# Rounding copies ahead of negated maxima, and the cross output product in another bank, in the slots of two attention passes

**Profiler page.** One profiled execution on the slowest core, in us unless ns is written; L12 is line 12 of the kernel. 1 busy time (PEld: TensorE's weight loads), 2 busy tenths in 40 slices (PEclk: granted clock), 3 DMA queues, 4 the chain that ended last, 5 costly groups with the idle time before them and its releaser, 6 DMA issues.

```text
span 626.4 us, 14025 instructions
## 1 busy us (share of the span) xinstructions
PE 529.5 (85%) x5226; PEld 288.9 (46%) x5226; DVE 454.5 (73%) x1017; ACT 332.5 (53%) x572; POOL 215.0 (34%) x333
## 2 busy tenths in 40 slices
PE   2587878699999999999988887778999987989884
PEld 0254454223333333333334555543443466878773
DVE  4466656778899898998945577837667757958586
ACT  2165646358778778777766466550111163427761
POOL 6113211701111331331231415062344274766342
PEclk9889989779999999999999799998999997979798
DMA  5448541030001101021002123044755600001001
GB/s 152 108 120 231 140 119 50 2 102 2 2 2 53 29 25 52 2 54 52 2 2 70 40 66 103 3 136 138 257 172 178 222 0 2 2 17 35 2 18 50
DMA packets 44542, 44.04 MB, mean 70 GB/s; under 512 B 6902, under 2 KB 35318, under 8 KB 44342
## 3 DMA queue, kind: packets, MB, share of 16 engines
q1 hardware_dynamic: 42460, 42.01, 23.0%
q10 hardware_dynamic: 2016, 1.15, 0.7%
HBM read 25.18 MB, written 1.18 MB: 42 GB/s over the span
## 4 chain that ended last, share of the span: by engine, by line
PE 58%; DVE 12%; ACT 9%; issue 8%; DMA 7%; POOL 4%; ACTq 1%; SPq 1%; DVEq 0%; POOLq 0%
PE banks L1159 12%; PE banks L1139 7%; PE banks L1078 5%; PE banks L552 5%; PE banks L1752 4%; PE banks L462 4%; ACT probs L699 4%; PE banks L535 3%; DMA past_mem<-gates 2%; DMA shared<-neg_T 2%; PE banks L1170 2%; DVE rec_negmax L1388 1%; DVE left L412 1%; DVE shared L1866 1%; PE banks L1118 1%
## 5 line engine op out<-in xcount | busy, mean ns | idle before, releaser
L1388 DVE TENSOR_REDUCE rec_negmax<-banks 128x2 bf16<-128x512 f32 x256 | 165.7, 688 | 25.9 <-PE banks L1078 21.2
L1281 ACT ACTIVATE probs<-banks 128x1024 f32<-128x1024 f32 x128 | 130.9, 1024 | 52.0 <-PE banks L1139 51.1
L843 DVE TENSOR_REDUCE negmax<-banks 128x8 bf16<-128x1024 f32 x64 | 78.2, 1222 | 53.7 <-PE banks L510 53.7
L1078 PE MATMUL banks<-shared 62*128 62x512 bf16 x256 | 97.8, 401 | 4.2 <-DVE rec_negmax L1388 3.9
L1139 PE MATMUL banks<-shared 64*128 64x256 bf16 x512 | 97.3, 279 | 1.4 <-DMA shared<-rec_neg_T 1.4
L1159 PE MATMUL banks<-probs,past_mem 128*32 128x256 f32 x1024 | 83.2, 397 | 1.3 <-ACT o_T L1288 1.3
L699 ACT ACTIVATE probs<-banks 128x1024 f32<-128x1024 f32 x64 | 65.4, 1022 | 32.3 <-PE banks L535 32.1
L1752 PE MATMUL banks<-shared,w_r 128*128 128x512 f32 x128 | 61.2, 617 | 5.0 <-DVE shared L1866 5.0
L1139 PEld LDWEIGHTS banks<-shared 64*128 64x128 bf16 x512 | 29.9, 94 | 72.1 <-issue 65.6
L552 PE MATMUL banks<-probs,shared 128*32 128x128 f32 x1024 | 43.1, 288 | 14.6 <-ACT probs L699 14.4
L1866 DVE TENSOR_TENSOR shared<-past_mem,out_T 128x512 f32<-128x512 f32 x64 | 42.9, 694 | 15.2 <-DMA past_mem<-gates 14.1
(11 more groups left out here) (248 smaller groups left out, 983.3 us busy)
## 6 DMA issues: line engine op xcount, KB each, us to landing
past_mem<-gates SPq DMA_DIRECT2D x64, 256.0 KB, 5.1
shared<-qk_parts SPq DMA_DIRECT2D x90, 128.0 KB, 2.5
shared<-past_mem SPq DMA_DIRECT2D x30, 128.0 KB, 2.4
xk_T<-in_x_T SPq DMA_DIRECT2D x4, 256.0 KB, 3.3
w_r<-in_w_r SPq DMA_DIRECT2D x1, 1024.0 KB, 6.1
shared<-rec_neg_T SPq DMA_DIRECT2D x64, 2.0 KB
xk_T<-in_ctx_T SPq DMA_DIRECT2D x4, 256.0 KB, 3.4
past_mem<-in_ctx_T SPq DMA_DIRECT2D x8, 128.0 KB, 2.2
```

The costliest lines, as they stand in the source:

```text
L843: nc.vector.tensor_reduce(c.negmax[:, i % 2, :].rearrange("p (r j) -> p r j", r=2)[:, :, 4 * half:4 * half + 4], c.max_pair.rearrange("p ( ...
L1078: self.nc.tensor.matmul(c.max_banks[r], c.QT[64 * r:64 * r + 62, g % 2, j, off:off + P], c.rKT[64 * r:64 * r + 62, j, :], start=True, stop ...
L1281: nc.scalar.activation(c.probs[:, i % 4, :], c.score_pairs[i % 2], ACT.Exp, scale=HEAD_SCALE)\
L1388: self.nc.vector.tensor_reduce(out, c.max_banks[r].rearrange("p (a t) -> p a t", a=NP_PAST), AX_X, ALU.max, negate=True).then_inc(s["rec_m ...
```

**Old kernel.**

| | before |
|---|---|
| median of 3 runs | 627.39 us |
| the profiled execution's own time | 628.19 us |
| its span in the trace | 626.4 us |
| PE busy | 529.5 us (85%) |
| DVE busy | 454.5 us (73%) |
| ACT busy | 332.5 us (53%) |
| POOL busy | 215.0 us (34%) |
| PE share of the chain that ended last | 58% |
| DVE, ACT, DMA shares of that chain | 12%, 9%, 7% |

**Computes.**

```python
# self attention (first), and cross attention (second), per block of 128 tokens
q, k, v = x @ Wq + bq, x @ Wk + bk, x @ Wv + bv     # k, v of ctx in cross
attn = softmax(q @ k.T * SCALE)                      # 16 heads, 128 x 128
out  = merge_heads(attn @ v) @ Wo + bo
# cross: local softmax + a windowed softmax over blocks; the kernel folds both into one, with a factor 2.0
x = layernorm(x + attention(x))
...
# between the two: a recursive attention on past states and a gate; after them a mixture of experts, and layer two
```

**Patch.** In the self and the cross pass ACT's window work (rounding a projection, copying an output) comes before the copy of the negated maxima and its DMA instead of after them. In the cross pass the output product of block t-4 goes to bank 0 instead of bank 7, and PE issues it after the turning of the normalised block t-3 and before the value projection, instead of before the first value products; it no longer waits for the copy of the negated maxima but for `norm` and the output addition before it. DVE adds the output behind the bias of the values. The value projection's columns move within bank 0.

```diff
-    c.v_cols = c.banks[:, 0, 0:P]
-    c.out_cols = c.banks[:, 7, 3 * P:4 * P]
+    c.v_cols = c.banks[:, 0, 2 * P:3 * P]
+    c.out_cols = c.banks[:, 0, 3 * P:4 * P]
     def turn_ctx(i):
         pe.wait_ge(*s.after(ph + "ctx", i + 1))
+        if cross and i >= 2:
+            pe.wait_ge(*s.after("cross_out", i - 1))
     def turn_norm(i):
         pe.wait_ge(*s.after(ph + "norm", i + 1))
-        if cross and i:
-            pe.wait_ge(*s.after("cross_out", i))
-        elif i + 3 <= B:
+        if i + 3 <= B:
             pe.wait_ge(*s.after(ph + "neg", i + 3))
     def cross_out(i):
         pe.wait_ge(*s.after("cross_ctx_t", i + 1))
-        pe.wait_ge(*s.after("cross_neg", min(i + 4, B)))
+        pe.wait_ge(*s.after("cross_norm", min(i + 2, B)))
+        if i:
+            pe.wait_ge(*s.after("cross_out", i))
 # PE's slot
             turn_ctx(t - 3)
-        if cross and 0 <= t - 4 < B:
-            cross_out(t - 4)
         if 0 <= t - 2 < B:
             values(t - 2, 0)
             scores(t - 2, 1)
...
             turn_norm(t - 3)
...
+        if cross and 0 <= t - 4 < B:
+            cross_out(t - 4)
         if t < B:
             project_v(t)
# ACT's slot
+        if t:
+            window(t - 1)
         if 0 <= t - 1 < B and not (cross and t - 1 < 2):
             copy_neg(t - 1)
             rows(t - 1)
-        if t:
-            window(t - 1)
# DVE's slot
-        if cross and 0 <= t - 4 < B:
-            add_out(t - 4)
         if 0 <= t - 3 < B:
             normalise(t - 3)
...
         if cross and 0 <= t - 4 < B:
+            add_out(t - 4)
             statistics(t - 4)
# first product of the next stage in bank 0
-        pe.wait_ge(*(s.after("gau_base", p) if p else s.after("cross_norm", B)))
+        pe.wait_ge(*(s.after("gau_base", p) if p else s.after("cross_out", B)))
```

**After the run.** Change in run time: -1.1%.

| | before | after |
|---|---|---|
| median | 627.52 us (4 runs, 626.36 to 629.92) | 621.83 us (4 runs, 617.89 to 626.98) |
| ratio, 95% interval | | 0.9886 (0.9837 to 0.9936) |
| the profiled execution's own time | 628.19 us | 626.98 us |
| its span in the trace | 626.4 us | 625.2 us |
| PE busy | 529.5 us (85%) | 533.5 us (85%) |

The kernel became faster, by 0.6 to 1.6% (the 95% interval). The profiled execution was the longest of the four and its span is only 1.2 us shorter, so where the time went has to be read stage by stage. The passes are measured here from the start of the first block's first exponential to that of the last block's, read from the timelines; a "slot" is the distance between two of them.

What follows compares the result with a forecast made beforehand. The prediction took PE to bound both passes, through short chains with ACT. Its terms summed as 627.4 - 7 (cross pass) - 1.5 (net, self pass gain less landing) = 619 us, range 612 to 626.

Steps and rivals of the forecast that it cites:

- 7 us in the cross pass: Cross pass: saving forecast from moving the output product, 9.2 us less 2 us for other limits near.
- 1.5 us net elsewhere: Self pass gain of 5 us, less 3 to 4 us eaten by the maxima's landing, in the cross pass too.
- nine times 0.85 us, less 2: Cross slots without other work there: 0.85 us saved in each of nine, with 2 us taken off for other limits.
- 0.85 us a slot off the chain in nine slots: Cross pass: copy, handover and output product leave the chain, 0.25 + 0.14 + 0.46 us; product free in nine slots.
- 0.39 us in each of the four slots with a projection: Cross pass: the product costs about its 0.46 us in these four slots, so each saves only 0.39 us.
- 0.6 us in nine slots of the self pass: Self pass: rounding first saves about 0.6 us in each of nine window slots, 5 us; later landing eats 3 to 4.
- The strongest way to the other side: Thirteen window slots, both passes: late rows expose about 1 us each plus 0.7 us; 22 against 14 gained, 635 us; slower 0.08.

**Why the prediction was right, and where its terms were wrong.**

The main cause. A pass is measured here from the first block's first exponential to the last block's, and a slot is the distance between two of them. The gain is the cross pass, 84.0 us before and 76.7 and 75.8 us in two traces of the changed kernel. Most of it is the output product's leaving the chain between the first exponential and the value products: with that part alone the kernel took 622.65 us against 627.95, and the cross pass 78.5 us. The rest, about 2 us, is ACT's rounding ahead of the copy in the four cross slots that round a projection. That part alone, without the moved product, gave nothing: the kernel took 630.93 us.

The forecast was 619 us, from 7 us in the cross pass and 1.5 us net elsewhere. Measured were 621.83 us, and 618.98 us when it was run again. Sign, place and sum hold; that the sum holds is in part luck. Of the 7.3 us that the cross pass lost in the first trace, 2.1 are one slot in which the clock has a part, 2.3 are the four slots that round a projection, which took both parts of the change, and only 3.0 are the other slots, for which 5.6 us had been booked (nine times 0.85 us, less 2). The errors cancelled. The terms:

- "0.85 us a slot off the chain in nine slots": the mechanism was right, the size was not. Slots in which nothing is rounded shrank by about 0.4 us where PE had other work (4.84 to 4.40, 5.22 to 4.82) and by about 0.6 at most (4.92 to 4.31, 5.83 to 5.22). The three terms taken out were 0.25 us (copy), 0.14 us (handover) and 0.46 us (product). But before, the chain left the exponential after 0.90 us for the copy, and the value products behind the output product took 0.57 us:

```profile
363.89 0.90 issue
```

```profile
365.63 0.57 PE banks L552 x16
```

Now the chain needs all of the exponential. So 0.90 + 0.25 + 0.14 + 0.46 + 0.57 = 2.32 us to the end of the value products became 1.03 + 0.05 + 0.64 = 1.72, a gain of 0.60. And the product is not free behind the second maxima products: where PE had a transposition or a projection to do as well, its 0.22 us is on the chain again.
- "0.39 us in each of the four slots with a projection": with the product alone moved, the four slots that round one did not change at all (5.49 and 5.06 us). The chain over the copy, its DMA's issue, the rounding and DVE was as long. It took both parts of the change to gain 0.48 to 0.67 us there. A part of the change that was booked under the self pass paid here.
- A term that was missing: the first slot with an output product fell from 9.93 to 7.87 us, and to 6.39 in the second trace. In the three traces with the product in its old place this slot is 9.9 to 10.1 us, in the four with it moved 6.39 to 7.89. Part of that is the clock: from 340 to 350 us it was 0.78 before and 0.88 and 1.00 in the two traces of the changed kernel. How large the part is stays open.
- "0.6 us in nine slots of the self pass, of which the landing of the maxima's row (the DMA that carries the negated maxima to the next scores) eats 3 to 4": the slots did shrink, from 5.50 to 4.82 us. But the landing ate all of it: the self pass took 80.9 and 80.3 us, against 79.9 before and 80.7 in another kernel with ACT's old order. The step that failed is its size. The row's DMA took the same at the first long wait, 4.55 us before and 4.51 after. It left 0.58 us later in the slot (1.76 us after the slot's start against 1.18), and PE, with the rounding out of its way, had done its other work 0.6 us sooner (4.46 against 5.06 us). The two add up, and the idleness before the scores grew from 0.72 to 1.86 us; at the second long wait it grew from 2.51 to 2.95. Behind the first PE waited 0.64 us more, for the parts of the projection, and ran at half clock (0.66 granted from 60 to 70 us against 1.00 before), and the next slot took 7.60 us for 4.69. With two loads of 1024 KB taken out of that stretch in both kernels, rounding first is 2.9 us ahead in the self pass (73.2 us against 76.1).
- The strongest way to the other side, rows landing behind the projection's own parts in all thirteen slots that round one, did not happen: in most of them the slot is 4.82 us with no idleness at all. What made the two long waits was the two large loads of 1024 KB. At the first, w_r held up the parts (5.1 to 5.5 us to land, against 2.4 to 2.7 with it late) and the row among them. At the second no part was in flight; in the changed kernel's timeline and its table of DMA issues, the load of x into Y leaves just ahead of the row and takes 6.5 us, and the row takes 5.79 us (the chain of waits), so that both land within 0.2 us of each other. (The table's 0.5 KB is one row of 128 values; the load is 16 x 128 such rows.)

```profile
84.22 0.81 SPq L2780 DMA_DIRECT2D Y<-in_x  x1
```

```profile
Y<-in_x SPq DMA_DIRECT2D x1, 0.5 KB, 6.5
```

```profile
84.74 5.79 DMA shared<-neg_T
```

The two leave from different engines, SP and ACT. The Trainium skill, page "DMA: Bandwidth & Descriptors", section "Issuing engines are not separate DMA queues", says that DMAs started by different engines run on the same 16 DMA engines and interleave, whichever engine started them. The trace agrees with that: 4 KB on ACT's queue took 5.79 us beside 1024 KB on SP's, and with the loads moved the wait moved.

What stays open: which of the two loads costs how much was not tried apart, and neither was why the clock fell after one wait and not after another.

**What to carry to other kernels.**

Two orders on two engines can hide each other. In the cross slots that round a projection, the product's new place alone gave nothing and ACT's new order alone cost about 0.5 us a slot; both together gave 0.48 to 0.67 us. Before booking a wait as saved, follow the second-longest chain through the same slot. Ask too what lands while the shortened stretch runs: here a DMA of 4 KB on which the next step depends took 4.5 and 5.8 us when it was issued within 5 us of a load of 1024 KB from another queue. Issuing two such loads, which nobody needed early, 5 and 39 us later took the changed kernel from 618.98 to 613.29 us, and only then did ACT's new order pay in the self pass.

**What the runs showed of the hardware that had not been expected.**

The cost of a wait of PE was more than its length. In the changed kernel PE stood idle 1.86 us, ran a short burst of scores, stood idle 0.64 us more, and had half clock (0.50 granted) from 61 to 67.5 us; that slot took 7.60 us. In the second trace of the same kernel the two waits were 1.88 and 1.98 us and the slot 8.98 us. Without the second wait both are 7.0 us, where the slot is 4.60 us in the changed kernel with the loads late, at full clock: 2.4 us that are not the wait. The kernel with the product alone moved had 0.89 and 0.75 us idle, half clock from 63.5 to 66.5 us and a slot of 6.43 us, while the kernel before kept the full clock behind 0.72 us idle, with 4.69 us. The length of one wait does not tell: with the loads late, single waits of 1.55 and 1.49 us left the granted clock at 1.00.

Four runs of the changed kernel spread over 9.1 us, more than its gain. Whether such stretches make the spread is not shown: the mean granted clocks of the four (0.942, 0.947, 0.940, 0.958 for 626.98, 623.6, 620.06, 617.89 us) do not put them in order.
